# Mixture-of-experts blocks in two waves of nodes, the first among the edge tiles of the first layer

### What is the reference?

```python
x = x + gnn0(layernorm(x))      # agg[dst] += w_edge * h[src], h = x @ w_nbr; plus x @ w_own + bias
x = x + ffn0(layernorm(x))      # top 2 of 8 experts for each node: 256 -> 1024, gelu, -> 256
x = x + gnn1(layernorm(x))      # three graph convolutions with normalised degrees, layernorm, relu
x = x + ffn1(layernorm(x))      # slice attention over 64 slices in 8 heads
```

### What was edited?

The nodes are split into two waves: wave A is node tiles 0 to 23 (TA = 24), wave B tiles 24 to 48. Each wave has its own list of places, with 55 halves (23 whole blocks and 9 single ones) in A and 57 (24 and 9) in B: 112 halves in 65 blocks, where there were 105 in 57.

Wave A is placed and inverted between edge tiles 437 and 495, in 18 small steps of `place_vector`, 48 one-hot pairs (two pairs for every three tiles) and 5 steps of `inverse_vector`. From edge tile 512 on its first NPH = 16 whole blocks run between the edge tiles, one block for every BT = 16 tiles: each tile from 0 to 7 of them carries four TensorE instructions of W1, each tile from 8 to 15 four of W2; gelu stands at tiles 4, 6, 8 and 10, the gather of the next block at tile 2, and the scatter of a block at tile 12 of the next one. The whole-block loads stand on SyncE between `clear` and `token_rows`.

`later_experts` replaces `place`, `invert` and `experts`: the other 49 blocks (31 whole, 18 single, 80 halves), first the 16 left of A, then the 33 of B. Wave B is placed in the first 6 of them (three steps in each), its 50 pairs are made in the next 5 blocks, and its list is read three blocks before its first use. GpSimd scatters 360 columns of edges between these blocks; 22 early and 42 late ones are as before.

PSUM is shared anew: the edge tiles use two banks instead of three, the batches two instead of four, the blocks three, the gathered nodes one. The counting of equal edges takes six batches instead of twelve, with twice the work in each. The DRAM tensor `tokens` is laid out by tile instead of by lane. The weights of the experts lie over those tiles of `X` that are stored by then.

```diff
-EARLY = (22, 38, 66)
+EARLY = 22
 LATE = 42
 PLACED = 1
-SEEN, SHIFTS, COUNTING = 48, 4, (4, 12, 19, 25)
+PLACE_AT, LOADS_AT, PAIRS_AT, FOUND_AT, BLOCKS_AT, FREE = 437, 456, 456, 491, 512, 40
+STEPS_IN, PAIRS_IN = 3, 10
+SEEN, SHIFTS, COUNTING = 48, 4, ((4, 6, 12, 14), (20, 22, 24, 26))
...
-            first_steps(nc, ins, dram, c, moe, d, sb, pb, sem)
-            mixture(nc, ins, dram, c, moe, d, sb, pb, sem)
+            with ExitStack() as own:
+                area = here()
+                sb("area_e", [P, AREA // 4], F32, own)
+                x = expert_tiles(nc, c, area, sem, [pb(f"bank_r{k}", own) for k in range(8)])
+                assert x["end"] - area <= AREA
+                x.update(node=sb("node", [P, NT], F32, own), blk=sb("blk", [P, WAVE_B.WHOLE], F32, own), before=sb("before", [P, P], F32, own),
+                         ones=sb("ones", [P, P], F32, own), token=sb("token", [P, 2, NT], F32, own), spare=sb("spare_e", [P, COLS], F32, own))
+                earlier = first_steps(nc, ins, dram, c, moe, d, x, area, sb, sem)
+                later_experts(nc, ins, dram, c, moe, d, x, earlier, sb)
...
-def run_pool(nc, c, r, g):
+def run_pool(nc, c, r, g, also):
...
+        also(k)
...
-    rows = dram["tokens"].rearrange("(p t) d -> p t d", p=P)
+    rows = dram["tokens"].rearrange("(t p) d -> p t d", p=P)
     sp.wait_ge(q["x"], t + n)
-    sp.dma_start(rows[:, bass.ds(t, n), :], c["X"][:, bass.ds(t, n), :]).then_inc(q["rows"], 16)
+    sp.dma_start(rows[:, bass.ds(t, n), :], c["X"][:, bass.ds(t, n), :]).then_inc(q["rows"] if isinstance(t, int) and t < TA else q["rest"], 16)
...
-    psum, pT, pL = b["bank"][0:OH - 1], b["bank"][4:6], b["bank"][6:8]
-    d["pK"] = b["bank"][OH - 1]
+    bank = b["bank"]
+    psum = bank[0:2]
+    d["pK"] = bank[7]
...
+                wave_sync(sp, ins, moe, x, p, k, dict(rows=q["rows"], rest=q["rest"], stored=sum(1 for i in range(LAG + TA // TPB, NB) if i * ET // NB <= k)))
...
+                if LAG + 2 <= i < LAG + 2 + SEEN // SHIFTS // 2:
+                    for k, at in enumerate(COUNTING):
+                        if u in at:
+                            edge_counts(v, d, 2 * (i - LAG - 2) + k, at.index(u))
...
+class Wave:
+    def __init__(self, t0, t1, col, entry):
+        self.t0, self.t1, self.n = t0, t1, t1 - t0
+        nodes = min(t1 * P, N) - t0 * P
+        self.COLS = (2 * nodes + NE * (P - 1)) // P
+        self.SINGLES = NE + (self.COLS - NE) % 2
+        self.WHOLE = (self.COLS - self.SINGLES) // 2
+        self.NBLK = self.WHOLE + self.SINGLES
+        self.col, self.entry = col, entry
+        self.EN, self.PAIRS = NE * self.n, 2 * self.n
+        self.AWAY = [n for n in range(self.PAIRS) if squared(n)]
+    def whole(self, i):
+        return self.entry + i, self.col + 2 * i, 2
+    def single(self, j):
+        return self.entry + self.WHOLE + j, self.col + 2 * self.WHOLE + j, 1
+    def mixed(self, first):
+        rest = self.WHOLE - first
+        parts = [((2 * i + 1) * self.SINGLES, self.whole(first + i)) for i in range(rest)]
+        parts += [((2 * j + 1) * rest, self.single(j)) for j in range(self.SINGLES)]
+        return [block for _, block in sorted(parts)]
...
+def squared(n):
+    return n % 3 != 0
+WAVE_A = Wave(0, TA, 0, 0)
+WAVE_B = Wave(TA, NT, WAVE_A.COLS, WAVE_A.NBLK)
+COLS, NBLK = WAVE_A.COLS + WAVE_B.COLS, WAVE_A.NBLK + WAVE_B.NBLK
+SLOTS = COLS * P
+BLOCKS = [WAVE_A.whole(i) for i in range(NPH)] + WAVE_A.mixed(NPH) + WAVE_B.mixed(0)
+START_B = WAVE_A.NBLK
+assert len(BLOCKS) == NBLK and WAVE_A.WHOLE >= NPH and NPH % 2 == 0
...
+def pair_tile(n):
+    return PAIRS_AT + 2 * n // 3
...
+PLACE_STEPS, INVERSE_STEPS = 18, 5
...
+def inverse_pair(v, c, x, p, n):
+    w, k, t, s = p["w"], n % 2, n // 2, n % p["M"]
+    if n >= p["M"]:
+        v.wait_ge(p["s_in"], p["in0"] + n + 2 - p["M"])
+    if not squared(n):
+        v.tensor_scalar(p["rows"][:, s, :], c["lane"][:, :], p["lane_f"][:, k, t:t + 1], None, ALU.is_equal)
+    v.tensor_scalar(p["cols"][:, s, :], c["lane"][:, 0:w.COLS], p["col_f"][:, k, t:t + 1], x["token"][:, k, w.t0 + t:w.t0 + t + 1],
+                    ALU.is_equal, ALU.mult).then_inc(p["s_hot"], 1)
...
+def load_first(sp, ins, moe, x, b):
+    e, q, users = expert_of(sp, moe, b), weights_slot(b), slot_users(b)
+    w1 = ins["L0_ffn_W1"].rearrange("e (k p) h -> p e k h", p=P)
+    if users:
+        sp.wait_ge(x["s_mm1"], users[-1] * (HJ // 2) + HJ // 2)
+    sp.dma_start(x["w1"][q][:, :, :], w1[:, bass.ds(e, 1), :, :].rearrange("p o k h -> p (o k) h")).then_inc(x["s_w1"][q], 16)
...
+def wave_sync(sp, ins, moe, x, p, k, rows=None):
+    if k == LOADS_AT:
+        sp.wait_ge(p["s_one"], placed(p))
+        if rows is not None:
+            sp.wait_ge(rows["rows"], 16 * (TA // TPB))
+        for b in range(2):
+            load_first(sp, ins, moe, x, b)
+            load_second(sp, ins, moe, x, b)
+    b, r = divmod(k - BLOCKS_AT, BT)
+    if r == BT // 2 + 1 and 2 <= b + 2 <= NPH + 2:
+        if b + 2 == NPH and rows is not None:
+            assert rows["stored"] >= (FREE - TA) // TPB
+            sp.wait_ge(rows["rest"], 16 * rows["stored"])
+        load_first(sp, ins, moe, x, b + 2)
+    if r == 2 and 2 <= b + 1 <= NPH + 2:
+        load_second(sp, ins, moe, x, b + 1)
...
+def wave_pool(nc, g, dram, moe, x, p, k, rows=None):
+    b, r = divmod(k - BLOCKS_AT, BT)
+    if k == BLOCKS_AT - 8:
+        g.wait_ge(p["s_one"], inverted(p))
+        if rows is not None:
+            g.wait_ge(rows, 16 * (TA // TPB))
+        block_tokens(nc, g, dram, moe, x, 0)
+    if r == 2 and 1 <= b + 1 <= NPH + 1:
+        block_tokens(nc, g, dram, moe, x, b + 1)
+    if r == 12 and 0 <= b - 1 < NPH:
+        block_stores(nc, g, dram, moe, x, b - 1)
...
+def wave_tensor(pe, c, x, p, k):
+    if k == PLACE_AT + 5:
+        place_tensor(pe, x, p)
+    for n in range(WAVE_A.PAIRS):
+        if pair_tile(n) + 2 == k:
+            inverse_sum(pe, x, p, n)
+    if k == BLOCKS_AT - 3:
+        block_turn(pe, c, x, 0)
+    b, r = divmod(k - BLOCKS_AT, BT)
+    if 0 <= b < NPH:
+        if r < HJ:
+            j, n = r // 2, r % 2
+            if n == 0 and 4 * b + j >= 2:
+                pe.wait_ge(x["s_h"], 4 * b + j - 1)
+            block_first(pe, x, x["bank"][5 + j % 2], b, j, n)
+        else:
+            if r == HJ:
+                if b + 1 < NPH:
+                    block_turn(pe, c, x, b + 1)
+                block_ready(pe, x, b)
+            m, i = (r - HJ) // 4, (r - HJ) % 4
+            for j in (2 * i, 2 * i + 1):
+                block_second(pe, x, early_half(x, m), b, m, j)
...
+def wave_scalar(act, c, x, p, k):
+    if k == PLACE_AT + 3:
+        place_scalar(act, p)
+    for n in WAVE_A.AWAY:
+        if pair_tile(n) - 1 == k:
+            inverse_distance(act, c, p, n)
+        if pair_tile(n) == k:
+            inverse_row(act, c, p, n)
+    b, r = divmod(k - BLOCKS_AT, BT)
+    if 0 <= b < NPH and r in (4, 6, 8, 10):
+        j = (r - 4) // 2
+        block_hidden(act, x, x["bank"][5 + j % 2], b, j)
...
+def wave_vector(v, c, moe, x, p, k, kept=None):
+    if 0 <= k - PLACE_AT < PLACE_STEPS:
+        place_vector(v, c, moe, x, p, k - PLACE_AT, kept)
+    for n in range(WAVE_A.PAIRS):
+        if pair_tile(n) == k:
+            inverse_pair(v, c, x, p, n)
+    if 0 <= k - FOUND_AT < INVERSE_STEPS:
+        inverse_vector(v, moe, x, p, k - FOUND_AT)
+    if k == BLOCKS_AT - 1:
+        v.wait_ge(p["s_one"], placed(p))
+        block_inputs(v, moe, x, 0)
+    b, r = divmod(k - BLOCKS_AT, BT)
+    if r == HJ + 2 and 0 <= b and b + 1 < NPH:
+        block_inputs(v, moe, x, b + 1)
+    if r == 1 and 0 <= b - 1 < NPH:
+        block_results(v, x, [early_half(x, m) for m in range(2)], b - 1)
...
+def later_experts(nc, ins, dram, c, moe, d, x, earlier, sb):
...
+        CHUNKS_B = -(-WAVE_B.PAIRS // PAIRS_IN)
+        FIRST = NPH + -(-PLACE_STEPS // STEPS_IN)
...
+            block_inputs(v, moe, x, NPH)
+            for b in range(NPH, NBLK):
+                if b + 1 == START_B:
+                    v.wait_ge(p["s_one"], placed(p))
                 if b + 1 < NBLK:
-                    inputs(b + 1)
-                if b > 1:
-                    v.wait_ge(s_st[b % 2], 16 * halves_before(b, 2))
-                v.wait_ge(s_mm2, b + 1)
-                for m in range(block_of(b)[2]):
-                    v.tensor_tensor(y[:, b % 2, m, :], pY[m][:, 0:D], b2[:, b % W, :], ALU.add).then_inc(s_y, 1)
+                    block_inputs(v, moe, x, b + 1)
+                for s in range(STEPS_IN * (b - NPH), min(STEPS_IN * (b - NPH + 1), PLACE_STEPS)):
+                    place_vector(v, c, moe, x, p, s)
+                if 0 <= b - FIRST < CHUNKS_B:
+                    for n in chunk(b - FIRST):
+                        inverse_pair(v, c, x, p, n)
+                if b == FIRST + CHUNKS_B + 1:
+                    for s in range(INVERSE_STEPS):
+                        inverse_vector(v, moe, x, p, s)
```

(52 more changed lines are left out.)

866 lines of the change are left out of this document (451 added, 415 removed).

### What did one profiled run look like?

How to read it: one execution, slowest core, us unless ns; L and a number is a source line. 1 busy time by engine, 2 the same in 40 slices (tenths; PEclk the granted TensorE clock), 3 DMA queues, 4 the chain that set the end, 5 groups by cost and what they waited for, 6 DMA issues and landing times. The chain is left out here.

```text
span 4365.6 us, 47498 instructions
## 1 busy us (share of the span) xinstructions
PE 3253.1 (75%) x15077; PEld 2484.5 (57%) x15077; DVE 1790.8 (41%) x5335; ACT 1496.2 (34%) x2892; POOL 2531.6 (58%) x2604
## 2 busy tenths in 40 slices
PE   1455565555446989988886798987989868999868
PEld 1344444444335777776764576655666645666547
DVE  4355565534353111111117333343333435676664
ACT  3233333323323112121115244443444434555520
POOL 6666666666643656565546666665666656666620
PEclk6677777777767999999988899988999979999978
DMA  6343334334312545554437454554544534555452
GB/s 194 111 122 109 117 115 118 116 108 120 101 40 98 176 157 179 172 185 156 157 124 269 124 146 136 149 159 116 144 138 142 166 107 143 150 153 152 135 175 103
DMA packets 396972, 609.34 MB, mean 140 GB/s; under 512 B 81648, under 2 KB 295319, under 8 KB 395943
## 3 DMA queue, kind: packets, MB, share of 16 engines
q0 software_dynamic: 115808, 279.40, 22.6%
q1 hardware_dynamic: 274182, 317.02, 22.4%
q10 hardware_dynamic: 6720, 9.74, 0.7%
HBM read 509.58 MB, written 96.33 MB: 139 GB/s over the span
## 5 line engine op out<-in xcount | busy, mean ns | idle before, releaser
L2983 POOL DMA_INDIRECT rows_h<-table,step_src x1138 | 1105.8, 972 | 688.6 <-issue 342.5
L3025 PE MATMUL bank_g<-rows_hl,counts_h 128*128 128x512 f32 x3773 | 1049.8, 422 | 89.0 <-issue 45.4
L975 POOL DMA_INDIRECT rows_r<-table,step_src x782 | 749.6, 959 | 405.2 <-issue 214.1
L3025 PEld LDWEIGHTS bank_g<-rows_hl,counts_h 128*128 128x128 f32 x3773 | 721.3, 194 | 301.9 <-issue 101.0
L1000 PE MATMUL bank_r<-rows_r,hots_r 128*128 128x257 f32 x1564 | 473.4, 457 | 457.4 <-ACT rows_r L985 227.3
L1000 PEld LDWEIGHTS bank_r<-rows_r,hots_r 128*128 128x128 f32 x1564 | 340.1, 227 | 567.6 <-ACT rows_r L985 261.6
L3184 ACT ACTIVATE counts_h<-piece_h 128x896 fp32r<-128x896 uint8 x539 | 498.1, 945 | 458.8 <-PE bank_g L3025 223.3
L1901 POOL DMA_INDIRECT kept_A<-one_d,place_d x424 | 420.7, 992 | 127.4 <-issue 127.1
L2016 PE MATMUL pY_e<-w_e,h_e 128*128 128x256 f32 x1680 | 421.7, 410 | 76.7 <-ACT h_e L1982 54.4
L1011 DVE TENSOR_SCALAR hots_r<-lane,step_dst 128x128 f32<-128x128 f32 x782 | 210.3, 289 | 593.3 <-remote 365.2
L1982 ACT ACTIVATE h_e<-pH_e,prm_e 128x256 f32<-128x256 f32 (+1 forms) x456 | 179.6, 455 | 733.7 <-PE pH_e L2005 486.5
(11 more groups left out here) (397 smaller groups left out, 3864.9 us busy)
## 6 DMA issues: line engine op xcount, KB each, us to landing
w_e<-in_L_ffn_W SPq DMA_DIRECT2D x114, 1024.0 KB
piece_h<-kept_A SPq DMA_DIRECT2D x539, 112.0 KB
kept_A<-zero_r SPq DMA_DIRECT2D x189, 112.0 KB
rows_h<-table,step_src POOLq DMA_INDIRECT x1138
table<-ACC SPq DMA_DIRECT2D x51, 256.0 KB
kept_sw<-vec_g SPq DMA_DIRECT2D x49, 256.0 KB
rows_r<-table,step_src POOLq DMA_INDIRECT x782
b_e<-in_L_ffn_b SPq DMA_DIRECT2D x57, 128.0 KB
```

What stands on the lines that cost most here:

```text
L975: nc.gpsimd.indirect_dma_start(out=r["rows"][:, x, 0:D], out_offset=None, in_=r["table"][:, :], in_offset=bass.IndirectOffsetOnAxis(ap=c[" ...
L2983: nc.gpsimd.indirect_dma_start(out=d["rows"][:, x, :], out_offset=None, in_=tables[l - 1][:, :], in_offset=bass.IndirectOffsetOnAxis(ap=c[ ...
L3025: mm = pe.matmul(sums, d["counts"][:, n % CV, x % PC, :], both.both(t), start=(x == 0 and i >= RINGED[l]), stop=(x == NT - 1))
```

### How long did it take before?

| what | value |
|---|---|
| median of the runs | 3795.33 us |
| span of the profiled execution (the page gives no other time of it) | 4365.6 us |
| PE busy | 3253.1 us (75%) |
| GpSimd (POOL) busy | 2531.6 us (58%) |
| VectorE (DVE) busy | 1790.8 us (41%) |
| ScalarE (ACT) busy | 1496.2 us (34%) |
| mean granted TensorE clock | 0.861 |
| mean DMA traffic | 140 GB/s |

### Faster or slower?

New time over old: 0.9896, so faster.

The changed kernel takes 3756.57 us, median of 4 runs (3750.16 to 3759.40), against 3794.81 us for the kernel before on the same chip (4 runs): 0.9896 of it, 95% interval 0.9884 to 0.9907. That is 38 us, or 1.0%, faster. The forecast was 105 us faster.

The account below looks back on a forecast made before the run. POOL was taken as 84% committed among the edge tiles, with PE half idle, and PE as filling the experts' stage. At the runs' pace 101 + 10 - 82 - 125 = -96 gave 3699, moved to 3690 us; range 3590 to 3830.

Parts of the forecast that it names:

- what fills the edge tiles: Edge tiles with blocks: POOL needs 50.2 us and PE 47.5 for 32 tiles; with waits 54 against 41.4 before, +101 us.
- The 4 us added for waits between engines: Edge tiles with blocks: 4 us for 32 tiles, as PE, gelu and POOL's scatter wait for each other.
- The slower rival: Edge tiles: PE's idle time stays beside the added work, 70.3 us for 32 tiles, 3830 us in all; chance 0.22.
- the clock rival: Edge tiles with blocks: TensorE's clock stays at 0.75, +72 us, 3762 in all; chance 0.11 together with the port.
- placing wave A: Among the edge tiles: 43 us of DVE work in 58 tiles, mostly covered by the ring's 32 tiles; +10 us.
- the weights: Edge tiles: loads queue behind `token_rows`, W2 of block 14 issued about when needed; one wait of 0 to 15 us.
- the rival of 3747: Shared port: DVE's 57 us of the gap move beside POOL and each delays it; chance 0.11 together with the clock.
- the gap: Between edge tiles and experts: the 97 us of `place` and `invert` go, some 3 us stay; -94 profiled, -82 at runs' pace.
- the remaining experts: Later experts' stage: POOL's 518 DMAs, 663 us, exceed PE's 619 and bound it at 668; -125 us.
- even scaling: All stages: times of the profiled execution multiplied by 0.869, the runs' median over its span, called plausible.
- POOL waiting little for `y`: Sign of being right: the later blocks take 670 to 715 us with few POOL waits for `y`.
- the last step: Whole kernel: from 3699 us at the runs' pace, moved a little towards the profiled sum's 3631, to 3690 us.

Follow-up runs that it names:

- the second execution: The kernel before, profiled again with no edit, because the profile ahead of the prediction was 570 us longer than the runs' median: span 3797.6 us.
- the first profiled execution: The kernel before, unchanged, in the profile that the prediction read: span 4365.6 us, against a median of 3795.33 us in the runs.
- tokens first: The changed kernel with GpSimd gathering the tokens of block b + 2 ahead of the scatters in `later_experts`: 3724.07 us, ratio 0.9815.

### Why was the prediction right and wrong?

**Right: what fills the edge tiles.** The prediction had 50.2 us for 32 tiles as POOL's bound; measured are 51.1, and taking gathers away brings out PE at 48.6, where it had 47.5. The 4 us added for waits between engines were for the most part not there: PE waited 13.4 us in 400 for scaled rows, where it had waited 158.6 in 500 in the kernel before. First the changed kernel, then the kernel before:

```profile
PE bank_r L1009 <- ACT rows_r L992: 13.4, 14, 3.3
PE bank_r L2124 <- issue: 6.9, 1, 6.9
```

```profile
PE bank_r L1000 <- ACT rows_r L985: 158.6, 88, 4.3
```

The slower rival (70.3 us for 32 tiles) is thereby out. The clock of the stretch went to 0.98, so the clock rival is out too, though its 3762 lies within 6 us of the result: that is chance. The term was +86 and not +101, 6.9 of it the wait for a load told below.

One premise was wrong and did no harm. The prediction had POOL 84% committed before the change, with 73 us of waits for a ring slot. In the second execution POOL waits for next to nothing between 550 and 1050 us:

```profile
POOL rows_r L975 <- issue: 106.9, 351, 0.3
POOL rows_r L975 <- PE bank_r L1000: 13.4, 44, 0.3
```

Its 395 gathers and the 0.3 us before each fill the 500 us. So POOL was the bound of the edge tiles already, and what PE waited for was POOL's pace. The blocks put 64 more DMAs (16 blocks, four each) into a full list: 64 x 1.27 = 81 us, which with the 6.9 us wait is the +86 within 2 us.

**Right: placing wave A.** +9.0 against +10.

**Right: the weights.** The prediction named W2 of block 14 behind `token_rows`, one wait of 0 to 15 us. It is the 6.9 us in the fence above. SyncE's queue, and then PE:

```profile
1101.72 0.40 SPq L1164 DMA_DIRECT2D tokens<-X  x1
1102.88 0.37 SPq L2052 DMA_DIRECT2D w_e<-in_L_ffn_W  x1
```

```profile
1110.45 2.05 PE L2124 MATMUL bank_r<-w_e,h_e 128*128 128x256 f32 x4 [6.91 <-issue]
```

The load of W2 (L2052) is issued right behind the batch's tokens (L1164), and PE takes up the second product 7.6 us later; loads of these weights between 1040 and 1160 us landed 6.1 to 11.5 us after their issue. The profile gives "issue" for this wait and not the load; that it is the load is my reading of the order in time. The 32 tiles from 736 on, in which it falls, take 57.3 us, where those before take 49 to 55. It recurs with 7.0 to 7.8 us wherever block 14 stands among the edge tiles, and is absent with twelve early blocks.

**The port.** The gathers beside the blocks took 955 ns in the mean (250 of them), exactly what they took before:

```profile
L979 POOL DMA_INDIRECT rows_r<-table,step_src x250 | 238.8, 955 | 76.2 <-issue 71.0 <-PE bank_r L1009 5.2
```

So the rival of 3747, which comes within 10 us of the result, does so by chance: its 57 us are not in this stretch. But single gathers elsewhere do take longer beside one operation of VectorE. The counting adds two SBUF tiles of 848 columns 12 times (L2477, 1.03 us each), between 238 and 464 us:

```profile
298.32 1.90 POOL L979 DMA_INDIRECT rows_r<-table,step_src  x1 [0.30 <-issue]
```

```profile
298.15 1.05 DVE L2477 TENSOR_TENSOR parts_d<-parts_d,ints_d 128x848 f32<-128x848 f32 x1
```

The 17 gathers that overlap it took 1.34 us in the mean, 8 of them over 1.2; the other 765 took 0.96, 3 of them over 1.2. That is some 6.6 us in all (4.4 in the second execution of the kernel before, by the same count), far from 57. These are pairs in time; no run took the operation away. The Trainium skill's rule ("SBUF — State Buffer", the "DVE blocks DMA" trap) thus finds no support beside the blocks; whether L2477 is of the kind that it speaks of, no run tells. The prediction's own test of it was weak: of its 44 scatters only 16 lie in the 25 us of `place`, and these took 1.036 us against 0.971 for the other 28.

**Mis-sized: the gap.** -67.7, not -82. The direction and the mechanism are right; the size came from scaling 94 us of the first profiled execution by 0.869. From the last router product of the edge tiles to the experts' first matmul that execution took 99.6 us (1274.8 to 1374.3) and the second 76.3 (1081.7 to 1158.1), which is 0.77; the changed kernel takes 5.4. The one-hot sums alone took 62 us in the first and 33 in the second.

**The step that failed: the remaining experts.** The prediction put it: "At the runs' pace POOL's 663 exceeds PE's 619: POOL becomes the bound, 668 (-125)." Both numbers of the difference were off. The kernel before needs 770 us there and not 912 x 0.869 = 793, which is 23 us of the missing 51. The other 28 are that the changed stage takes 696 and not 668 (which was the list's 663 and 5 more without a source). PE's own work there is 586 us (scatters left out) and not 619, so that POOL becomes the bound was right, and a list without order losses takes 657 (tokens first), 11 below what I had. But I took the bound to be the list's length and looked no further at its order. In the kernel before the same order stood and did little harm (15 us), since POOL had room between scatters to catch up. In a list with little room each scatter ahead of a gather is a delay of PE, PE's delay comes back to POOL at the scatter of `y`, and PE's clock falls from 0.99 to 0.94 on the way. So the step put the order and the clock at nothing without a reason, and took the kernel before from an even scaling. Of the signs that the prediction named, the edge tiles (52.0 us for 32 tiles from 512 to 768, PE 95% busy), the gap and the stage's 696 us fell inside its bounds or at their edge; "POOL waiting little for `y`" did not: 43.6 us.

**And the last step:** moving the sum from 3699 towards the sum in profiled time (3631) went the wrong way, as that sum rests on the first profiled execution alone: it took 202 us from this stage.

Taken together, 51 of the 56 us between the sum of -96 and the measured -40 are in the experts' stage, 14 in the gap, 7 in small changes at both ends, and the edge tiles give 16 back. By cause, the even scaling made 37 us of it (23 in the experts' stage, 14 in the gap) and the order with what follows from it the other 28 (39, less the 11 by which the list itself was shorter than forecast).

### What carries over to other kernels?

When work of the bounding engine moves out of a stage, the lists of the other engines that stay in it come into the open: work out each one's length against the new work, and its order as well, because in a list with little slack a transfer that nobody waits for must not stand ahead of one that somebody does (32 us here, and 51 where the list had 41 us of room). A single profiled execution far above the runs is no basis for terms that are differences of stages: the parts were not slowed by one factor. And where PE begins to wait, count its waits and the slower clock of what it does after them: here 73 + 36 us with sixteen early blocks and 37 + 17 us with four.

### What did the runs show of the hardware?

GpSimd issued indirect DMAs at some 1.27 us from start to start (0.95 to 0.99 busy and 0.30 between) whatever they moved, gathers of 128 rows and scatters of 128 single bytes alike. This was the bound of the changed kernel's two stages, in which the DMA engines were busy 0.57 to 0.64 of the time, and of the edge tiles before (0.45). The Trainium skill's page "Perfetto Trace Analysis" (DMA Optimizations) says that where generating descriptors is the bottleneck, spreading DMAs over the engines that can issue them may help. That the issuing of one queue, and not the DMA engines, was the bottleneck agrees with these rows; what GpSimd does in the 0.97 us, no run shows. No run tried another engine either, and what helped was the order within the one queue (32.5 us) and moving 16 of its DMAs to where it was idle (12.4 us of the medians).

The same 3110 TensorE instructions took 586 us at a granted clock of 1.00, without waits, and 622 us at 0.94, with 73 us of waits among them.
